# The order of SP's stores and loads at the end of the preparation

## What was changed

The two loads of the first W_Q and W_K pairs and the store of all of W_Q and W_K are issued when four groups are split, and no longer behind the eighth. The stores of W_O follow behind the eighth group, then the gates. The load of the first sequence's columns, which stood between the loads and the stores, now comes last. The transfers themselves, their sizes and shapes, and what SP waits for at the end are the same.

```diff
@@ prepare, block.sync @@
-            sp.wait_ge(weights_lo, 8)
+            sp.wait_ge(weights_lo, 4)
             for s in range(2):
                 sp.dma_start(f32(keep[f"w_in{s}"][:]), f32(qk_split[:, s])).then_inc(staged, 16)
-            sp.wait_ge(ln["split"], 1)
-            sp.dma_start(f32(keep["h_in"][:]), f32(keep["hT"][:, 0])).then_inc(keep["h_loaded"], 16)
             sp.dma_start(dram["qk_split"].rearrange("g p c -> p g c"), f32(qk_split[:].rearrange("p g v n -> p g (v n)"))).then_inc(split_stored, 16)
+            sp.wait_ge(weights_lo, 8)
             for u in range(2):
                 heads = dram["wo_split"].rearrange("(g u) p c -> u p g c", u=2)[u]
 
...
             sp.wait_ge(gates_ready, 1)
             sp.dma_start(dram["gate_rows"], gates[:]).then_inc(gates_stored, 16)
+            sp.wait_ge(ln["split"], 1)
+            sp.dma_start(f32(keep["h_in"][:]), f32(keep["hT"][:, 0])).then_inc(keep["h_loaded"], 16)
             sp.wait_ge(r_loaded, 5 * 16)
             sp.wait_ge(staged, 2 * 16)
             sp.wait_ge(split_stored, 5 * 16)
```

## The program it belongs to

```python
mod = (_silu(L0_c) @ L0_wmod).reshape(L0_c.shape[0], 6, 1, -1)
sa, ca, ga, sb, cb, gb = (mod[:, 0], mod[:, 1], mod[:, 2], mod[:, 3], mod[:, 4], mod[:, 5])
...
h = _layernorm(x, axis=-1) * (1 + ca) + sa
x = x + ga * _L0_attn_ref(h, L0_attn_W_K, L0_attn_W_Q, L0_attn_W_V, L0_attn_W_O)
h = _layernorm(x, axis=-1) * (1 + cb) + sb
x = x + gb * _L0_ffn_ref(h, L0_ffn_rw1, L0_ffn_rb1, L0_ffn_rw2, L0_ffn_rb2, L0_ffn_W1, L0_ffn_b1, L0_ffn_W2, L0_ffn_b2)
```

## The kernel as it stood

| | before |
|---|---|
| median of 3 runs | 1054.16 us (1052.14 to 1056.2) |
| the profiled execution | 1052.09 us, span 1050.1 us |
| PE, DVE, ACT, POOL busy | 89%, 81%, 80%, 70% of the span |
| granted TensorE clock in the first four slices of 26.25 us | 0.9, 0.5, 0.8, 0.9 or more |

### Profiler output for the unedited kernel

The page is one execution under the profiler, slowest core; times in us unless marked ns, Lnnn a source line. Parts: engine busy times, 40 slices in busy tenths (PEclk is TensorE's granted clock), DMA queues, the critical chain, the costliest instruction groups (busy, mean ns, idle before and its releaser), DMA issues. The chain is left out here.

```text
span 1050.1 us, 26709 instructions
## 1 busy us (share of the span) xinstructions
PE 939.7 (89%) x6072; PEld 847.2 (81%) x6072; DVE 849.6 (81%) x2518; ACT 845.1 (80%) x2104; POOL 730.1 (70%) x1056
## 2 busy tenths in 40 slices
PE   3379999999999999999999999999889949998980
PEld 3268888888889888898888988898677848888980
DVE  5568999999999999899999999999747636766775
ACT  2569999999999999999999999999755518977860
POOL 4227877787777877788777877778624674778880
PEclk9589999999999999999999999999987858999995
DMA  7666677776677676767777767776360129898736
GB/s 187 200 178 186 184 189 187 200 219 167 186 213 207 181 195 187 196 177 217 187 188 222 196 167 205 195 204 182 86 200 24 62 83 289 250 296 238 232 99 240
DMA packets 146881, 196.93 MB, mean 188 GB/s; under 512 B 21467, under 2 KB 95086, under 8 KB 146832
## 3 DMA queue, kind: packets, MB, share of 16 engines
q1 hardware_dynamic: 139024, 185.80, 63.3%
q0 software_dynamic: 4544, 8.47, 2.3%
q10 hardware_dynamic: 3264, 2.10, 0.7%
HBM read 79.55 MB, written 43.33 MB: 117 GB/s over the span
## 5 line engine op out<-in xcount | busy, mean ns | idle before, releaser
L685 POOL TENSOR_SCALAR probs<-probs,inv_sum 128x512 f32<-128x512 f32 (+3 forms) x512 | 265.4, 530 | 166.1 <-DVE inv_sum L839 165.9
L784 ACT ACTIVATE probs<-probs,neg_max 128x512 f32<-128x512 f32 (+3 forms) x512 | 284.4, 563 | 33.4 <-DVE neg_max L854 32.4
L854 DVE CUSTOM_DVE_ANT_0 probs<-ps_scores,mask 128x512 f32<-128x512 f32 (+3 forms) x512 | 236.3, 481 | 22.6 <-PE ps_scores L940 21.3
L835 DVE TENSOR_TENSOR pt_lo<-ps_probsT,pt_hi 128x384 fp32r<-128x384 f32 (+1 forms) x256 | 209.9, 824 | 32.8 <-ACT pt_hi L755 32.4
L696 POOL TENSOR_TENSOR z_mix<-z_rows,z_hi 64x512 fp32r<-64x512 f32 x127 | 163.8, 1290 | 19.1 <-POOL z_hi L694 2.0
L755 ACT ACTIVATE pt_hi<-ps_probsT 128x384 fp32r<-128x384 f32 (+1 forms) x256 | 166.6, 704 | 6.1 <-PE ps_probsT L962 0.9
L939 PE MATMUL ps_scores<-k_twice,q_both 128*128 128x256 f32 (+2 forms) x512 | 164.6, 332 | 6.7 <-DMA k_pad<-k_lo 1.8
L962 PE MATMUL ps_probsT<-ident,probs 128*128 128x128 f32 x1280 | 161.2, 273 | 0.0
L940 PE MATMUL ps_scores<-k_pad,q_both 128*128 128x256 f32 (+2 forms) x512 | 161.1, 325 | 0.0
L954 PE MATMUL ps_z<-pt_lo,values 128*128 128x256 f32 (+2 forms) x512 | 160.6, 324 | 0.0
L953 PE MATMUL ps_z<-pt_hi,values 128*128 128x256 f32 (+2 forms) x512 | 156.7, 327 | 3.7 <-DVE pt_lo L835 3.7
(11 more groups left out here) (220 smaller groups left out, 2206.4 us busy)
## 6 DMA issues: line engine op xcount, KB each, us to landing
k_twice<-k_hi SPq DMA_DIRECT2D x256, 128.0 KB, 2.8
hT<-split_weights SPq DMA_DIRECT2D x39, 512.0 KB
slots<-empty_records SPq DMA_DIRECT2D x32, 520.0 KB, 4.2
k_pad<-k_lo SPq DMA_DIRECT2D x128, 128.0 KB, 2.5
wo_in<-wo_split SPq DMA_DIRECT2D x32, 512.0 KB, 4.2
w_in<-qk_split SPq DMA_DIRECT2D x63, 256.0 KB, 2.6
z_mix<-z_hi SPq DMA_DIRECT2D x63, 256.0 KB, 2.9
split_weights<-weight_split SPq DMA_DIRECT2D x32, 256.0 KB, 3.8
```

The source lines that it names most:

```text
L685: nc.gpsimd.tensor_scalar(probs[u][:, at], probs[u][:, at], inv_sum[:, u, k:k + 1], 1.0, ALU.mult, ALU.mult).then_inc(normed, 1)
L784: nc.scalar.activation(probs[u][:, s_cols(qt)], probs[u][:, s_cols(qt)], ACT.Exp, bias=neg_max[:, u, k:k + 1], scale=-1.0, accum_out=row_s ...
L835: nc.vector.tensor_tensor(pt_lo[:, a:b], ps_pt[:, a:b], f32(pt_hi[:, a:b]), ALU.subtract).then_inc(pt_lo_done, 1)
L854: nc.vector.tensor_tensor_reduce(probs[u][:, s_cols(qt)], ps_s[k % 2][:, 0:WIDTH[qt]], mask[:, S - WIDTH[qt]:S], -SM_SCALE, HUGE, ALU.add, ...
```

## Measured

The kernel needs nearly the same time, 0.41% less.

The changed kernel takes 1049.76 us (median of 6 runs, 1046.44 to 1051.54) against 1054.26 us for the kernel before (6 runs, 1051.41 to 1056.2). The ratio is 0.9959, with a 95% interval of 0.9941 to 0.9977: faster by 0.41%, or 4.3 us, with 2.4 to 6.2 us in the interval. The forecast was 1048.6 us in a range of 1046 to 1052.

What follows compares the result with a forecast made beforehand. The prediction took the DMA queue to end the preparation; started 5.85 us earlier, it would end just ahead of VectorE, so the barrier comes 5.7 us sooner and all later work with it: 1048.6 us, range 1046 to 1052.

Steps and rivals of the forecast that it cites:

- the queue, and not an engine, set the end: End of the preparation: VectorE is through at 45.24 us, but SP waits until 50.9 us for its last transfer to land.
- The length of the queue's stretch: DMA queue with the change: first 2.6 MB 7.1 us, W_O to 42.7 us, columns 1.4 us more, landed at 44.7 us.
- VectorE would set the end: End of the preparation with the change: columns land just ahead of VectorE's 45.24 us; with the barrier, 45.9 us.
- The start: DMA queue's first issue: 5.85 us earlier, at about 25.8 us, since the four groups needed were split by 24.75 us.
- everything behind the barrier would move up unchanged: Attention and later stages: the 5.7 us gained at the barrier stay whole, since no later work or transfer differs.
- a half clock kept for longer: Earlier attention stage: halved clock kept one 26 us slice longer, up to 13 us lost, 1061.6 us; slower given 0.04.
- The sum: Whole kernel: barrier ends at 45.9 us in place of 51.56, 5.7 us less; 1048.6 us, 0.53% less.

## Looking back

### Why the prediction came out nearly right, and which steps failed

**The main cause.** The kernel became faster because the DMA queue that ends the preparation began 5.5 us earlier and then ran without a gap. Before, 5.2 MB were issued from 30.60 us on and had landed at 50.9 us, with VectorE through since 45.24 us. With the change the first issue came at 25.13 us, the last landing at 46.6 us, and the attention's first instruction moved from 51.56 to 47.14 us; in a second profile of each kernel it moved from 52.06 to 46.31 us. Two parts of the change are both needed: the earlier wait, and that the load of the first sequence's columns (`h_in`, 0.5 MB) no longer stands ahead of the store of W_Q and W_K. With the wait for four groups alone the queue stood empty for 3.8 us behind the staged weights (from 27.7 to 31.6 us), because the store of W_Q and W_K was stuck behind the wait for the columns, and the first instruction came only 1.57 us earlier. With the new order alone it came 1.65 us later, 0.42 us of it because the whole preparation lay later in that run. The two together gave 4.42 us: the order is worth something only because it lets the early start run on. The times go the same way, with less to tell them apart: 1051.59 us for the earlier wait alone, with an interval that just includes no difference, and 1054.56 us for the order alone, against 1054.08.

**That the queue, and not an engine, set the end** of the preparation was right for the kernel before, and so was the reading that all bytes in front of the barrier count. Loads of 1 MB and stores of 4.2 MB drained from one queue; what moved the end was when the queue's stretch started and that it had no hole.

**The length of the queue's stretch** is the step that failed. The forecast put W_O's stores at 9.8 us and the columns' load behind them at 1.4 us, 11.2 us in all, so that the queue would end just ahead of VectorE. Measured, the two took 12.7 us. Some 1 us of the difference goes with the columns' place. From the start of the queue's first piece to the start of its last, the same 5.2 MB took 18.7 and 18.9 us in the two profiles of the kernel before and 18.8 us with the load put between W_Q and W_K and W_O. In the four profiles with the load in the last place (the changed kernel twice, the same without the wait for the columns, and the new order alone) they took 19.4 to 20.0 us. Another 0.3 us is W_O itself, which took 10.1 us in the kernel before (40.4 to 50.5 us). At the barrier the place cost 0.6 to 1.1 us: VectorE's idle time ahead of the attention's first instruction, which leaves out that the whole preparation lies some tenths earlier or later from run to run, was 1.55 and 1.16 us in the two profiles of the changed kernel, 0.52 us with the load ahead of W_O, and 0.48 us with it last but not awaited. The forecast carried a rate read from a full queue over to the queue's tail. In the changed kernel's last 2 us the rate is this (42 to 47 us in slices of 0.125 us, mean busy share of the 16 DMA engines in tenths above, GB/s below):

```profile
DMA  8888888979969979996897965503231010000000
GB/s 188 197 180 197 197 188 188 221 147 242 254 156 246 176 184 315 311 385 188 287 377 246 336 238 230 229 33 131 98 131 66 33 66 33 0 0 0 0 0 0
```

From 45.0 us on the engines are busy half of the time or less on the mean, W_O has landed at 45.4 us, and SP waits 1.2 us more for the columns. The Trainium skill, "DMA: Bandwidth & Descriptors", section "Why a DMA increments its semaphore by 16 and not by 1", says that a DMA runs on up to 16 engines which finish independently, and that only the full count means that all has landed. The trace agrees as far as it goes: the mean busy share is 0.5 to 0 from 45.0 us on, the last piece starts at 46.2 us, and the wait goes on until 46.6 us. Why the tail is longer with the columns last than with them in the middle was not tried.

**That VectorE would set the end** therefore did not hold in the changed kernel: it idled 1.55 and 1.16 us ahead of the first instruction. Where the columns' tail was out of the way, VectorE and the landing of W_O ended within 0.2 us of each other, and the first instruction came at 45.78 and 45.87 us, against the 45.9 us that the forecast gave for the change.

**The start** was forecast from a split that ended at 24.75 us; in the profile after it ended at 25.11 us, and VectorE's last instruction also came 0.35 us later. That is the execution, not the change: in the second profile of the changed kernel the first issue came at 24.70 us and VectorE's last instruction of the preparation at 44.46 us, 0.09 us earlier than in the first profile of the kernel before.

**That everything behind the barrier would move up unchanged** failed too. The attention's start lies in a stretch where TensorE's clock is granted at half. In three profiles where its first matmul came at 53.7 us or later, the clock rose 8.0 to 9.6 us behind it; in four where it came at 52.2 us or earlier, 14.0 to 14.2 us behind it. In an eighth, of the changed kernel without the wait for the columns, it rose 2.9 us behind it for a spell (50.9 to 54.3 us), and again after 13.2 us. In the changed kernel the late rise took 1.6 us back: it was 4.42 us ahead at the first instruction and 2.76 us at the attention's first output sum, the first addition to `acc` (5.75 and 4.13 us in the second profiles of both kernels). The loss can be seen where it falls. Here are the first of six projections on TensorE, one instruction of VectorE ahead of a wait for TensorE and the one behind that wait, of the kernel before and then of the changed one:

```profile
64.54 0.40 PE L91 MATMUL ps_proj<-hT,w_in 128*128 128x512 f32 x1
65.61 0.28 DVE L854 CUSTOM_DVE_ANT_0 probs<-ps_scores,mask 128x128 f32<-128x128 f32 x1
66.72 0.69 DVE L854 CUSTOM_DVE_ANT_0 probs<-ps_scores,mask 128x512 f32<-128x512 f32 x1 [0.82 <-PE ps_scores L940]
```

```profile
60.37 0.63 PE L91 MATMUL ps_proj<-hT,w_in 128*128 128x512 f32 x1
61.19 0.28 DVE L855 CUSTOM_DVE_ANT_0 probs<-ps_scores,mask 128x128 f32<-128x128 f32 x1
63.96 0.69 DVE L855 CUSTOM_DVE_ANT_0 probs<-ps_scores,mask 128x512 f32<-128x512 f32 x1 [2.47 <-PE ps_scores L941]
```

In the second row the changed kernel is still 4.42 us ahead, in the third 2.76. In between VectorE waits for TensorE, 0.82 us before and 2.47 us with the change: the six projections follow each other every 0.23 us at full clock in the kernel before, and every 0.43 us at half clock in the changed one. Ahead of that wait the late clock cost the changed kernel nothing.

The forecast held something of this kind, a half clock kept for longer, but as a way to lose 13 us and end slower. The Trainium skill, "TensorE: Matmul & The Clock Gate", section "What's actually happening", says that the moment of the rise varies between runs of one kernel. Here it moved by 0.7 us between two profiles of the kernel before and by 0.1 us between two of the changed one, and the groups of three and four profiles did not overlap. In the kernel before it came within a run of sixteen matmuls without a gap that began at 58.77 us; in the changed kernel the same run, from 54.35 to 58.8 us, ended without one. Whether the early start causes the late rise, or the profiles fell that way by chance, is not settled.

**The sum.** The forecast was 5.7 us at the barrier and all of it kept. At the first instruction 4.42 and 5.75 us came about in the two pairs of profiles, or 4.8 and 5.3 us counted from VectorE's end; at the first output sum 2.8 and 4.1 us were left, and at the attention's last one 3.0 and 4.9 us. At VectorE's last instruction of the kernel they were 0.9 and 4.4 us, so the experts, in which nothing was changed, took up to 2 us more or less from profile to profile. The timed difference, 4.3 us with an interval of 2.4 to 6.2 us, holds all of these and cannot tell them apart. Half a per cent, 5.3 us, was not reached: the forecast leaned to more than that, with 0.53 against 0.43, by terms that were 0.4 to 0.9 us too hopeful at the tail and left out 1.6 us at the clock. That the time still lies within 1.2 us of the forecast is in part luck, as the runs' own spread is larger than these terms.

### What to carry to other kernels

Where a phase ends on a barrier that waits for stores, find when the DMA queue starts and whether it has gaps: issue what is ready, and put nothing with an unmet wait ahead of ready work, since one waiting load holds up every store behind it on that engine's queue (here the queue then stood empty for 3.8 us). Order the rest so that the last transfer isn't a small one that could have gone earlier, and don't wait at the barrier for data whose user has a wait of its own; either was worth 0.6 to 1.1 us at the barrier here. Then look at what the earlier next stage meets, its granted clock first, before the gain is carried to the end.

### What the runs showed of the hardware

- W_O's stores, whose runs are 1 KB by their shapes, went mostly at 180 to 215 GB/s with the DMA engines 0.8 to 0.9 busy, and the 2 KB runs of W_Q and W_K at 350 to 395 GB/s. The Trainium skill, "DMA: Bandwidth & Descriptors", section "Specifications", gives 512 B as the smallest transfer for line rate; here 1 KB had about half the rate of 2 KB. A 1 KB piece took 0.069 us of an engine (1779 pieces from 41.0 to 49.6 us of the kernel before, the 16 engines 90% busy) and a 2 KB piece 0.089 us (881 pieces from 34.8 to 39.6 us, the engines fully busy), so most of the difference lies in the time of a piece and not in idle engines. W_O's stores also cover only 64 partitions each, and whether that lengthens a piece was not told apart.
- A stage that starts 4.4 to 5.8 us earlier can have its clock rise at nearly the same moment: at 62.6 and 63.8 us in two profiles of the kernel before, and at 63.5 and 62.6 us in two of the changed one.
